# Selective-scan kernel on eight cores: the B and C rows of a pair fetched in two transfers instead of one

### Which function is being tuned?

```python
def _mamba(xn, ...):                       # D_INNER 512, D_STATE 16
    xi, z = jnp.split(xn @ W_in, 2, axis=-1)
    xc = silu(causal_conv4(xi) + conv_b)
    dt_lo, Bm, Cm = jnp.split(xc @ W_xp, [DT_RANK, DT_RANK + D_STATE], axis=-1)
    delta = softplus(dt_lo @ W_dt + dt_bias)
    def step(h, inp):
        dt_t, B_t, C_t, u_t = inp
        h = h * exp(dt_t[..., None] * A) + (dt_t * u_t)[..., None] * B_t[:, None, :]
        return h, einsum('bdn,bn->bd', h, C_t)
    y = (scan of step) + xc * D_skip
    return (y * silu(z)) @ W_out

xn = _layernorm(x)
x = x + (_mamba(_layernorm(xn, ln_g, ln_b), ...) + xn) + ffn(xn)
```

### What does the change do?

Each BC transfer of 1024 KB (four rows, to 128 partitions) becomes two of 512 KB: the two B rows, then the two C rows. Each half has a semaphore of its own for each slot. Drives wait for the B half (`part` 0), weighings for the C half (`part` 1), and so does the load of row 1's `x` for a B half. Both still wait for the same weighing before they overwrite a slot.

```diff
-        bc_in = [sem(f"bc_in{n}") for n in range(BC_SLOTS)]
+        bc_in = [[sem(f"{half}_in{n}") for n in range(BC_SLOTS)] for half in ("b", "c")]
...
                 n, arrivals = bc_slot(row, pair)
-                eng.wait_ge(bc_in[n], arrivals)
+                eng.wait_ge(bc_in[part][n], arrivals)
...
-                    source = rows_out[row, :, first:first + 4, :].rearrange("r j l -> r (j l)")
-                    sp.dma_start(BC[:, n, :, :].rearrange("p j l -> p (j l)"),
-                                 source[None, :, :].to_broadcast([P // REPLICAS, REPLICAS, 4 * L])).then_inc(bc_in[n], 16)
+                    for part in range(2):
+                        source = rows_out[row, :, first + 2 * part:first + 2 * part + 2, :].rearrange("r j l -> r (j l)")
+                        sp.dma_start(BC[:, n, 2 * part:2 * part + 2, :].rearrange("p j l -> p (j l)"),
+                                     source[None, :, :].to_broadcast([P // REPLICAS, REPLICAS, 2 * L])).then_inc(bc_in[part][n], 16)
```

### What did one profiled run look like?

The page is one execution under the profiler, slowest core; times in us unless marked ns, Lnnn a source line. Parts: engine busy times, 40 slices in busy tenths (PEclk is TensorE's granted clock), DMA queues, the critical chain, the costliest instruction groups (busy, mean ns, idle before and its releaser), DMA issues.

```text
span 487.4 us, 6320 instructions; the slowest of 8 cores (481.0 to 487.4 us)
## 1 busy us (share of the span) xinstructions
PE 454.7 (93%) x2184; PEld 327.1 (67%) x2184; DVE 454.5 (93%) x362; ACT 370.9 (76%) x549; POOL 430.7 (88%) x185
## 2 busy tenths in 40 slices
PE   8989988999999998989799999999999898988886
PEld 7436756677568876476468876767657785646774
DVE  4768999899999999999999999999899999999994
ACT  3799999679997689599799679779898665675530
POOL 2307999999899999969899999999989999999991
PEclk9887886888888899999988888888888889899999
DMA  7678101001486511001278510100373902000001
GB/s 216 226 219 311 56 0 44 1 0 45 108 278 207 163 43 45 0 2 43 56 261 274 165 44 1 44 1 0 67 276 112 300 24 67 0 0 1 2 0 44
DMA packets 16800, 45.64 MB, mean 94 GB/s; under 512 B 1264, under 2 KB 11376, under 8 KB 12928
## 3 DMA queue, kind: packets, MB, share of 16 engines
q1 hardware_dynamic: 16480, 44.98, 29.5%
q10 hardware_dynamic: 288, 0.26, 0.2%
HBM read 39.99 MB, written 5.24 MB: 93 GB/s over the span
## 4 chain that ended last, share of the span: by engine, by line
POOL 34%; PE 31%; issue 13%; DVE 11%; ACT 8%; DMA 2%; POOLq 0%; DVEq 0%; ACTq 0%; SPq 0%
POOL h L1231 23%; POOL h L1244 8%; PE general L582 7%; DVE h L1135 7%; PE y_du L723 6%; PE general L589 6%; DVE drive L1105 3%; ACT L749 3%; PE general L611 2%; PE general L622 2%; ACT decay L939 2%; PE general L635 2%; PE y_du L703 2%; DMA BC<-rows_out 2%; ACT decay_p L939 1%
## 5 line engine op out<-in xcount | busy, mean ns | idle before, releaser
L1231 POOL TENSOR_TENSOR h<-h,BC 128x1024 f32<-128x1024 f32 (+1 forms) x110 | 296.0, 2715 | 9.9 <-DVE h L1135 9.5
L723 PEld LDWEIGHTS y_du<-eye,h 128*128 128x128 f32 x1024 | 129.9, 152 | 44.5 <-issue 22.1
L723 PE MATMUL y_du<-eye,h 128*128 128x128 f32 x1024 | 146.1, 296 | 13.8 <-POOL h L1231 11.4
L1135 DVE TENSOR_TENSOR_SCAN h<-decay,drive 128x1024 f32<-128x1024 f32 x66 | 150.2, 2276 | 2.3 <-issue 1.4
L1135 DVE TENSOR_TENSOR_SCAN h<-decay_p,h 128x1024 f32<-128x1024 f32 x60 | 136.4, 2274 | 2.8 <-POOL h L1244 1.4
L939 ACT ACTIVATE decay_p<-DELTA,negA 128x511 f32<-128x511 f32 x120 | 77.8, 681 | 34.1 <-DVE h L1135 33.7
L939 ACT ACTIVATE decay<-DELTA,negA 128x511 f32<-128x511 f32 x136 | 89.7, 711 | 0.7 <-DVE h L1135 0.6
L1105 DVE TENSOR_TENSOR drive<-y_du,BC 128x1024 f32<-128x1024 f32 x66 | 80.5, 1219 | 2.3 <-ACT y_du L889 1.5
L749 ACT ACT_TABLE_LOAD x50 | 64.2, 1283 | 2.5 <-PEq L1312 1.7
L1244 POOL TENSOR_TENSOR h<-YGT,BC 128x1024 f32<-128x1024 f32 x26 | 61.4, 2370 | 0.0
L582 PE MATMUL general<-XNT,W_u 128*128 128x512 f32 x96 | 51.3, 667 | 3.5 <-DVE HG L1038 3.3
(11 more groups left out here) (104 smaller groups left out, 450.4 us busy)
## 6 DMA issues: line engine op xcount, KB each, us to landing
BC<-rows_out SPq DMA_DIRECT2D x30, 1024.0 KB, 7.8
XHT<-out SPq DMA_DIRECT2D x4, 512.0 KB, 3.8
out<-XHT SPq DMA_DIRECT2D x8, 256.0 KB, 2.2
CPRE<-x SPq DMA_DIRECT2D x3, 512.0 KB, 11.1
out<-CPRE SPq DMA_DIRECT2D x3, 512.0 KB, 2.9
W_in<-w_in SPq DMA_DIRECT2D x2, 512.0 KB, 9.3
rows_out<-xp_rows SPq DMA_DIRECT2D x8, 128.0 KB, 3.6
HG<-w_gate SPq DMA_DIRECT2D x1, 768.0 KB, 8.8
```

The source lines that it names most:

```text
L723: last = pe.matmul(yT[:, t * P:(t + 1) * P], h[:, (STEPS * b + s) % H_RING, j, t * P:(t + 1) * P], eye[:, :], is_transpose=True, start=(pa ...
L1135: nc.vector.tensor_tensor_scan(h[:, g % H_RING, :, :].rearrange("p a b -> p (a b)"), decayed.rearrange("p a b -> p (a b)"), driven.rearran ...
L1231: nc.gpsimd.tensor_tensor(hs, hs, BC[:, n + 1 - steps:n + 1, 2:2 + states, :], ALU.mult).then_inc(weighted, steps)
```

### How fast was the old version?

| | us |
|---|---|
| median of 3 runs (490.62 to 492.66) | 491.3 |
| the profiled execution's own time | 489.23 |
| its span on the slowest core (core 3) | 487.4 |
| spans of all eight cores | 481.0 to 487.4 |

### Did it help?

Run time stayed within half a per cent, down by 0.21%.

The changed kernel takes 490.06 us, the median of 20 runs, against 491.18 us for the kernel before in 20 runs beside it. The ratio is 0.9979, with a 95% interval of 0.9971 to 0.9988: 0.6 to 1.4 us less. The fastest runs differ by 0.4 us (489.22 against 489.62), the slowest by 1.5 us (491.19 against 492.66).

The account below looks back on a forecast made before the run. The prediction took vector, pool and tensor engines as all busy about nine tenths of the span, the chain running mostly through the pool engine's weighings. Its sum was 491.3 - 0.5 = 490.8 us, range 488.8 to 493.0.

Parts of the forecast that it names:

- no change that counts: Whole kernel: a time within 0.5% of the kernel before, chance 0.77; faster by over 0.5% 0.12, slower 0.11.
- 0.5 us off the chain: Last row's chain: at most 1.1 us comes off, part taken back by the vector engine's scan and tensor engine's sums; 0.5 us.
- the last row is the place where the wait costs time: Start of the last row: the pool engine's drive waits for a BC transfer and idles 1.1 us.
- the only wait: Whole span: BC transfers touch the chain in one place only, 1.1 us once; no other compute engine waits for BC.
- the first drive that the pool engine makes: Start of the last row: this drive waits for the first of four BC transfers, which takes 7.83 us to land.
- back to back: Start of the last row: the queue issues four BC transfers one right after another from 373.45 us.
- the B rows would land about 2.2 us earlier: First pair of the last row's burst: half of a 4.5 us transfer is 2.2 us, covering the 1.1 us wait.
- the C half lands when the whole transfer did: First pair of the last row's burst: the C rows land no earlier or later than before the change.
- the halved packets might slow a burst a little: BC bursts: packets half as large might slow them a little; pairs after the first have slack of several steps.
- the strongest way to the other side: All eight cores: halved packets and doubled issues slow bursts by a fifth, row 0 by 3.6 us; about 494.5 us.

### Why was the prediction right, and which of its steps were off?

The prediction was 490.8 us, no change that counts, with 0.5 us off the chain. Measured were 490.06 us, and 1.1 us less than before (0.6 to 1.4). The stated range, 488.8 to 493.0 us, is almost four times as wide as the gain and holds the time of the kernel before too, so that the time fell into it says little about the mechanism. The steps have to be judged one by one.

**The main cause of the gain** is one wait. At the start of the last row the pool engine's drive of pair 4 needs only the B rows of that pair, but with one transfer for both it waited until the C rows had landed too: 1.1 us on two cores and 0.8 us on a third in the profile before, none on any core after. With the transfers kept in halves but this wait put back the kernel took 491.4 us against 491.21 us, ratio 1.000; with that one transfer left out of the kernel before it took 490.58 us, ratio 0.9988; with halves in the last row alone 490.69 us, ratio 0.9987. In the four profiles where the drive could start only when the C rows had landed too (the kernel before, the wait put back, halves in rows 0 to 2 alone, C first) the wait stands on 15 of 32 cores. In the other four (the change twice, halves in the last row alone, the transfer left out) it stands on none of 32. The intervals of the single times are wide (0.9976 to 0.9998 for the last row alone, 0.9976 to 1.000 for the transfer left out), so the cause rests on times and waits together.

**That the last row is the place where the wait costs time was right; that it is the only wait was true of one core.** The prediction took one wait of the pool engine for the only one that a compute engine has for BC in the whole span, as core 3 shows it. Halves in rows 0 to 2 alone gave a ratio of 1.0006. But other cores wait for BC in rows 0 and 2 as well, before the change (0.58 us on core 6, 0.20 us on core 5) and after it. In row 2 those waits, of up to 1.8 us, added nothing to the first eight scans in 22 of 25 cases over all profiles.

**Which transfer it is was told loosely.** The prediction spoke of the first drive that the pool engine makes. It is the drive of pair 4; the pool engine had made pair 1's at 366.51 us. The four transfers are not issued back to back either, but at 373.4, 374.1, 375.8 and 378.1 us. Pairs 4 and 5 are weighed together in the row before, so both slots come free at 373.4 us, and the drive of pair 4 is due 6.9 us later, after three more weighings. Pair 4 of row 2 has the same 6.9 us, so what sets the last row apart is that a wait costs time there. Why it is free in row 2, even at a granted clock of 0.81, is open.

**That the B rows would land about 2.2 us earlier was a little too much.** On the eight cores after, the B half landed 1.3 to 1.9 us ahead of its C half (core 0: 379.57 and 381.38 us, so 1.8 us). Half the bytes took 3.9 to 6.3 us, where whole transfers had taken 5.0 to 7.9 us. It was still enough for the 1.1 us. That the C half lands when the whole transfer did was right: 5.2 to 7.6 us after the first issue.

**The 0.5 us counted for the chain was right for that core and too small for the kernel.** This is the term of the sum that was mis-sized. Of the 1.1 us wait, 0.45 to 0.51 us reach the scans, by the eight scans at 26.48 and 26.54 us against 26.03 us. But the time is that of the slowest of eight cores over many runs, and the cost is not in proportion. With the wait put back, 1.40 us of it cost 1.26 us on one core at a granted clock of 0.81. On another core 1.57 us cost 2.75 us: the tensor engine went idle for 1.77 us, and 3.4 us at a granted clock of 0.50 followed. A wait that some cores have in some runs raises the slow runs most; the highest run fell by 1.5 us, the lowest by 0.4.

The spans and clocks of the single cores in the timed runs point the same way. Among cores with a mean granted clock of 0.86 to 0.88, spans of 489 us or more stand on 38 of 154 before, on 13 of 46 with the wait put back and on 15 of 54 with halves in rows 0 to 2 alone. They stand on only 5 of 55 with halves in the last row alone and on 8 of 52 with the transfer left out, all on one chip. In the changed kernel's own 20 runs it is 1 of 104. So kernels without the wait have fewer slow cores at the same clock. That this accounts for all of the other 0.6 us is the likeliest reading, not shown. The two kernels that take the wait away in the last row alone gained 0.5 us (491.21 - 490.69) and 0.6 us (491.21 - 490.58), so a small share from rows 0 and 2 is not ruled out. Their intervals reach 0.9976 and include the change's 0.9979.

**That the halved packets might slow a burst a little held.** The queue's share went from 29.5% to 31.1% for the same bytes. In row 0, from the first BC issue to the landing of all six pairs, the mean of the eight cores went from 23.9 to 25.0 us, so a twentieth more and not the fifth that the strongest way to the other side, 494.5 us, had supposed. The only wait for BC in row 0 that the changed kernel's profile names is one of 0.3 us on one core. So that way did not come about.

### What carries over to other kernels?

When two consumers need different parts of one transfer, split it only where the first consumer's wait is seen to cost time, and issue its part first; splitting elsewhere took queue time here (29.5% to 31.1%) and gave nothing that could be seen. A wait counted on one core of one profile is a sample: look at all cores, and at how close the others come to it (here landings of 5.0 to 7.9 us against a deadline of 6.9 us). A wait's length is not its cost. In the last row, where the tensor engine ran at 0.81, waits of 0.4 to 1.1 us cost 0.3 to 0.6 us and one of 1.4 us cost 1.3 us; at full clock waits of 0.6 to 1.6 us cost at most 0.06 us, though one of 0.47 us, with a stretch at 0.50 behind it, cost 0.44 us.

### What was not expected of the hardware?

The same 1024 KB transfer at the same place in the program took 5.0 us on one core and 7.9 us on another of the same execution. The long landing falls on one core of each two neighbours (0 and 1, 2 and 3, 4 and 5, 6 and 7): the one that issues later, counted from its own start. In the last row of the seven profiles that have pair 4's transfer this holds for all 28 pairs of neighbours, whole or in halves, and all 15 waits at its drive stand on the later core. That the two transfers get in each other's way is a reading of this pattern; no run changed the distance between them. Halving the packets from 8 KB to 4 KB at equal bytes raised the DMA engines' time for that queue by a twentieth (31.1 / 29.5 = 1.05). And an idle time of 1.77 us on the tensor engine was followed by 3.4 us at a granted clock of 0.50 on one core, while 1.60 us on another core of the same run left it at 0.81, so that one small wait can cost from nothing to 2.75 us. From 320 to 400 us of the changed kernel's profile the granted clock was 0.81 on cores 0 to 5 and 1.00 on cores 6 and 7, though all eight run the same program; in the kernel before's last row it was 0.81 on cores 0 to 3 alone. So which cores pay for the wait changes from run to run.
